# Layer 1 pairs laid out by (field, repetition), and its rows fetched in transfers of 32 and 8 fields

## The chip, the cores and the metric

The kernel runs on one core of one Trainium2 chip. The metric is the device time of one execution in microseconds (us). A core has five engines that run their own instruction streams and meet at semaphores: TensorE (PE in the profile, its weight loads PEld), VectorE (DVE), ScalarE (ACT), GpSimd (POOL) and SyncE (SP), which here only issues transfers. Transfers issued by SP, ACT and POOL are carried out by 16 DMA engines.

## The reference

39 embedding rows of 16 numbers are looked up for each of 1024 samples and go through three layers of a compressed interaction network and a small tower:

```python
e = jnp.stack([tbl_0[ids[:, 0]], ..., tbl_38[ids[:, 38]]], axis=1)      # (1024, 39, 16)
x0 = xk = e
for idx, (W, b) in enumerate([(w0, b0), (w1, b1), (w2, b2)]):           # W: (39, 39 or 64, 128)
    z = jnp.einsum('bhd,bkd,hks->bsd', x0, xk, W) + b[None, :, None]
    z = relu(z)                                                         # (1024, 128, 16)
    if idx != 2:
        xk = z[:, :64, :]
        direct.append(z[:, 64:, :])
    else:
        direct.append(z)
logit = jnp.sum(jnp.concatenate(direct, axis=1), axis=-1)               # (1024, 256)
h = relu(concatenate([logit, dense_ctx], axis=1) @ W_top1 + b_top1)     # 512
h = relu(h @ W_top2 + b_top2)                                           # 256
y = h @ W_top3                                                          # 1
```

## The kernel before

The batch is cut into 32 tiles of 32 samples; a tile has 512 columns (32 samples of 16 dimensions) and is 2 KiB wide in float32. The sum over pairs (h, k) of a layer is a matmul whose contraction runs over pairs: VectorE multiplies a left factor (rows of x0, copied by ScalarE into PSUM as `x0_slice`) with a right factor, and TensorE sums the products with the weights, accumulating in one PSUM bank per layer.

Layer 1 (index 0 in the code) uses the symmetry of its pairs: 40 padded fields are paired with the field `delta` places further on, for `delta` from 0 to 20, 21 rotations. 120 partitions hold 3 rotations of all 40 fields and 7 chunks hold the rest, so `x0_rot` is 120 partitions by 7 chunks by 512 columns. The partition is `r * 40 + h`, and chunk c of it holds rotation 3c + r. The left factor `x0_left` holds the field h itself in each of these partitions. The chunks form two groups, g = 0 with 4 chunks and g = 1 with 3. Each group has a product of its own, made by `product(s, 0, g)` at L523 and summed by `whole` at L372.

The looked up rows reach DRAM by `save_x0(t)`: ten indirect gathers by GpSimd into `gathered`, then two writes to `x0_dram` (60 rows per tile: 40 fields and the first 20 again, so that a rotation is a plain offset). `rotate_x0(t)` reads them back with one transfer for the left factor (L254, 240 KiB) and three per group for `x0_rot` (L260, 320 KiB each for group 0 and 240 KiB for group 1). `spread_x0` reads five slices of 256 KiB for the left factors of layers 2 and 3 (L267). After layer 1 of a tile, ScalarE writes half of its result (64 rows, 128 KiB, L661) to DRAM and SyncE spreads it over 128 partitions as `x1_spread` (L274, 1 MiB in runs of 8 KiB, each row eight times); the same happens after layer 2 with `x2_spread` (L281).

The layers are pipelined: step s of the main loop does layer 1 of tile s, layer 2 of tile s - 1 and layer 3 of tile s - 2. There is no planner; each engine's order is written out by hand, and SyncE's is `rotate_x0(s + 1)`, `spread_x0(s, (0, 1))`, `spread_x1(s)`, `save_x0(s + 2)`, `spread_x0(s, (2, 3, 4))`, `spread_x2(s - 1)`. Before the loop it does `save_x0(0)`, `rotate_x0(0)` and `save_x0(1)`. Layers 2 and 3 split most products into a high and a low part of reduced precision: ScalarE makes the high part (L625, L633), GpSimd or VectorE the low part (L329, L540), and TensorE multiplies these at L384 to L416. Layer 1 is done in full float32.

Of the kernel before, what the change touches and what calls it, by code (L numbers as in the profile page):

```python
# [21 lines left out]
COLS = BT * DIM  # L22
# [4 lines left out]
PADDED = 40  # L27
FETCHES = PADDED // QUAD
FETCH_SLOTS = 4


DELTAS = PADDED // 2 + 1
REP0 = 3
ROWS0 = REP0 * PADDED
CH0 = DELTAS // REP0
SAVED_ROWS = PADDED + PADDED // 2


R, C = 8, 16
# [26 lines left out]
def chunks_of(layer, g):  # L66
    return range(WIDTH * g, min(WIDTH * g + WIDTH, CH0 if layer == 0 else NI * NJ))


def there(s, layer):  # L70
    return 0 <= s - layer < TILES
# [46 lines left out]
def count(at):  # L118

    return at[0] - at[1] + 1  # L120


def count_half(at, half):
    return HALVES * (at[0] - at[1]) + half + 1


def build(nc, table, ids, bases, w0a, w0b, w1, w2, w1s, w2s, biases, dense_t, wt1, wt1d, wt2, wt3, out):
    ctx = ExitStack()
    with ctx:
        def sb(name, shape, dt=F32):  # L130
            return ctx.enter_context(nc.sbuf_tensor(name, shape, dt))
# [4 lines left out]
        def sem(name):  # L136
            return ctx.enter_context(nc.semaphore(name))
# [16 lines left out]
        x0_left = sb("x0_left", [ROWS0, COLS])  # L154
        x0_rot = sb("x0_rot", [ROWS0, CH0, COLS])
# [43 lines left out]
        left_landed = sem("left_landed")  # L199
        rot_landed = [sem(f"rot{g}_landed") for g in range(GROUPS[0])]  # L200
# [28 lines left out]

        x0_dram = nc.dram_tensor("x0_dram", (TILES, SAVED_ROWS, COLS), F32, kind="Internal")  # L230
        x1_dram = nc.dram_tensor("x1_dram", (TILES, HALF, COLS), F32, kind="Internal")
# [4 lines left out]
        @block.sync  # L236
        def _(sp):
            def save_x0(t):

                slot = t % FETCH_SLOTS  # L240
                sp.wait_ge(rows_gathered[slot], 16 * FETCHES * (t // FETCH_SLOTS + 1))
                for first, n in ((0, FETCHES), (PADDED, FETCHES // 2)):
                    dst = bass.AP(x0_dram, (t * SAVED_ROWS + first) * COLS,
                                  [[DIM, P], [QUAD * COLS, n], [1, DIM]])
                    sp.dma_start(dst, gathered[:, slot, 0:n, :]).then_inc(x0_saved[t % 2], 16)

            def rotate_x0(t):
                sp.wait_ge(x0_saved[t % 2], 32 * (t // 2 + 1))
                for g in range(GROUPS[0]):
                    if t > 0:  # L250
                        sp.wait_ge(made[0, g], t)
                    if g == 0:
                        src = bass.AP(x0_dram, t * SAVED_ROWS * COLS, [[0, REP0], [COLS, PADDED], [1, COLS]])
                        sp.dma_start(x0_left[:], src).then_inc(left_landed, 16)  # L254
                    c0, n = chunks_of(0, g)[0], len(chunks_of(0, g))
                    for r in range(REP0):
                        rows = slice(r * PADDED, (r + 1) * PADDED)
                        src = bass.AP(x0_dram, (t * SAVED_ROWS + REP0 * c0 + r) * COLS,
                                      [[COLS, PADDED], [REP0 * COLS, n], [1, COLS]])
                        sp.dma_start(x0_rot[rows, c0:c0 + n, :], src).then_inc(rot_landed[g], 16)  # L260

            def spread_x0(t, slices):
                for i in slices:
                    if t >= 2:
                        sp.wait_ge(slice_made, SLICE_NUMBER[t, 2, i] + 1)
                    src = bass.AP(x0_dram, (t * SAVED_ROWS + i) * COLS, [[0, C], [NI * COLS, R], [1, COLS]])
                    sp.dma_start(x0_spread[:, t % 2, i, :], src).then_inc(slice_landed[t % 2][i], 16)  # L267

            def spread_x1(t):
                if t > 0:  # L270
                    sp.wait_ge(half_made[1, 4], HALVES * t)
                sp.wait_ge(x1_saved, 16 * (t + 1))
                src = bass.AP(x1_dram, t * HALF * COLS, [[NJ * COLS, C], [0, R], [1, NJ * COLS]])
                sp.dma_start(x1_spread[:].rearrange("p j n -> p (j n)"), src).then_inc(x1_landed, 16)  # L274

            def spread_x2(t):
                if t > 0:
                    sp.wait_ge(half_made[2, 2], HALVES * t)
                sp.wait_ge(x2_saved, 16 * (t + 1))
                src = bass.AP(x2_dram, t * HALF * COLS, [[NJ * COLS, C], [0, R], [1, NJ * COLS]])  # L280
                sp.dma_start(x2_spread[:].rearrange("p j n -> p (j n)"), src).then_inc(x2_landed, 16)  # L281

            sp.dma_start(idx[:], ids).then_inc(ids_landed, 16)
            sp.dma_start(base_sb, bases).then_inc(ids_landed, 16)
            sp.dma_start(w0_sb[:], w0a).then_inc(w0_landed, 16)
            sp.dma_start(w0b_sb, w0b).then_inc(w0_landed, 16)
            save_x0(0)
            rotate_x0(0)
            save_x0(1)
            for s in range(TILES + 2):  # L290
                if s + 1 < TILES:
                    rotate_x0(s + 1)
                if s < TILES:
                    spread_x0(s, (0, 1))
                    spread_x1(s)
                if s + 2 < TILES:
                    save_x0(s + 2)
                if s < TILES:
                    spread_x0(s, (2, 3, 4))
                if 0 <= s - 1 < TILES:  # L300
                    spread_x2(s - 1)
                b = s // TOP_TILES
                if s % TOP_TILES == 4 and 2 <= b < TOPS:
                    sp.wait_ge(h1_done, 2 * (b - 1))
                    sp.dma_start(dense_sb[:, b % 2, :], dense_t[:, b * TOP_N:(b + 1) * TOP_N]).then_inc(
                        dense_landed[b % 2], 16)
            sp.wait_ge(out_written, 16 * TOPS)
# [194 lines left out]
        def _(dve):  # L502
            def factors(s, layer, g, chunks):

                if layer == 0:
                    dve.wait_ge(rot_landed[g], 16 * REP0 * (s + 1))
                    rows, right = ROWS0, x0_rot[:, chunks[0]:chunks[-1] + 1, :]
                else:
                    dve.wait_ge((x1_landed, x2_landed)[layer - 1], 16 * (s - layer + 1))
                    j = chunks[0] % NJ  # L510
                    rows, right = P, (x1_spread, x2_spread)[layer - 1][:, j:j + len(chunks), :]
                at = (s, layer, g if layer else 0)
                dve.wait_ge(slice_made, SLICE_NUMBER[at] + 1)
                bank = SLICE_BANK[at]
                return x0_slice[0:rows, bank:bank + 1, :].to_broadcast([rows, len(chunks), COLS]), right

            def product(s, layer, g):
                if there(s, layer):
                    held, chunks, slot = PROD_HELD[s, layer, g], chunks_of(layer, g), PROD_SLOT[s, layer, g]
                    if held is not None:  # L520
                        dve.wait_ge((lo_made if held[1:] in BY_POOL else used)[held[1:]], count(held))
                    left, right = factors(s, layer, g, chunks)
                    nc.vector.tensor_tensor(prod[0:ROWS0 if layer == 0 else P, slot, 0:len(chunks), :],  # L523
                                            left, right, ALU.mult).then_inc(made[layer, g], 1)
# [73 lines left out]
        def _(act):  # L598
            def take_slice(s, layer, g):
                if there(s, layer):  # L600
                    at, t = (s, layer, g), s - layer
                    bank, held = SLICE_BANK[at], SLICE_HELD[at]
                    if layer == 0:
                        act.wait_ge(left_landed, 16 * (t + 1))
                    else:
                        act.wait_ge(slice_landed[t % 2][g], 16 * (t // 2 + 1))
                    if held is not None:
                        if held[1:] in BY_VECTOR:
                            act.wait_ge(half_made[held[1:]], count_half(held, HALVES - 1))
                        else:  # L610
                            act.wait_ge(made[0, 1] if held[1] == 0 else made[held[1:]], count(held))
                    if layer == 0:
                        nc.scalar.copy(x0_slice[0:ROWS0, bank, :], x0_left[:]).then_inc(slice_made, 1)
                    else:
                        nc.scalar.copy(x0_slice[:, bank, :], x0_spread[:, t % 2, g, :]).then_inc(slice_made, 1)  # L615
# [199 lines left out]
```

## Time and profile before

| | |
|---|---|
| median of 3 runs | 1269.5 us (1267.48 to 1269.75) |
| profiled execution | 1271.87 us, of which the span is 1270.0 us |
| TensorE busy | 1193.6 us (94%), 4208 matmuls |
| VectorE busy | 1104.7 us (87%), 740 instructions |
| GpSimd busy | 1048.9 us (83%) |
| ScalarE busy | 795.0 us (63%) |
| DMA | 144762 packets, 192.75 MB, mean 152 GB/s |

Times in the trace count from the start of the span. A group of instructions is named by its line in the kernel, its engine, its operation and `out<-in`. "Idle before" an instruction is followed by what ended it. The chain of work that ended last is followed back from the last instruction, at each step to what released it.

### The profile page before, as it was taken

To read this page: it belongs to the slowest core of one execution; us is meant where nothing else is said; L and a number is where in the kernel's file an instruction comes from. 1 tells how busy PE (TensorE), PEld (TensorE's weight loads), DVE (VectorE), ACT (ScalarE), POOL (GpSimd) and SP (SyncE) were. 2 spreads that over 40 slices of the span, in tenths; PEclk is the share of its full clock that TensorE was granted. 3 is DMA by queue.
4 is the path that set the end of the run, shared out by engine and by line. 5 is a ranking of instruction groups with operands and counts; after the bars stand their busy time and mean duration, and the time that the engine had idled before them with its cause. 6 is when DMAs were issued, how large, how long until landed. Compare 5 with 4: busy or idle time off the path is not lost.

```text
span 1270.0 us, 12989 instructions
## 1 busy us (share of the span) xinstructions
PE 1193.6 (94%) x4208; PEld 795.7 (63%) x4208; DVE 1104.7 (87%) x740; ACT 795.0 (63%) x895; POOL 1048.9 (83%) x484
## 2 busy tenths in 40 slices
PE   0479999999999999999999999999999999999968
PEld 0146666666666666766666666666666666766745
DVE  1169999999999898999999989899999998899960
ACT  1147667666767667576666666666677656666741
POOL 6658999999999888898999988888999989566741
PEclk9789999999999999999999999999999999999987
DMA  6778766777776766667677666667667766663310
GB/s 192 159 168 194 166 168 158 178 165 166 165 164 160 171 151 151 147 158 168 157 176 161 167 159 144 146 152 180 159 161 172 172 145 149 150 163 86 83 38 0
DMA packets 144762, 192.75 MB, mean 152 GB/s; under 512 B 74738, under 2 KB 80182, under 8 KB 136246
## 3 DMA queue, kind: packets, MB, share of 16 engines
q1 hardware_dynamic: 128078, 177.15, 59.1%
q10 hardware_dynamic: 6376, 12.14, 3.6%
q0 software_dynamic: 10240, 2.64, 2.0%
q8 instruction: 33, 0.54, 0.2%
q14 instruction: 35, 0.29, 0.1%
HBM read 179.55 MB, written 12.32 MB: 151 GB/s over the span
## 4 chain that ended last, share of the span: by engine, by line
PE 89%; DMA 5%; DVE 3%; issue 2%; ACT 1%; POOL 1%; SPq 0%; DVEq 0%; ACTq 0%
PE z L372 31%; PE z L384 11%; PE z L386 11%; PE z L396 11%; PE z L405 7%; PE z L416 7%; PE z L407 7%; DVE prod L523 2%; DMA x_spread<-x_dram 2%; PE z L432 1%; PE z L443 1%; DMA x_dram<-x 1%; DMA x_rot<-x_dram 1%; PE z L434 1%; POOL gathered L318 1%
## 5 line engine op out<-in xcount | busy, mean ns | idle before, releaser
L329 POOL TENSOR_TENSOR lo<-prod,hi 128x2048 fp32r<-128x2048 f32 x160 | 740.8, 4630 | 112.7 <-ACT hi L625 73.7
L523 DVE TENSOR_TENSOR prod<-x_slice,x_spread 128x2048 f32<-128x2048 f32 x224 | 511.5, 2283 | 73.7 <-ACT x_slice L615 56.8
L372 PE MATMUL z<-prod,w_sb 128*128 128x512 f32 (+1 forms) x960 | 438.1, 598 | 51.4 <-DVE prod L523 51.4
L625 ACT CAST hi<-prod 128x2048 fp32r<-128x2048 f32 x160 | 305.0, 1906 | 130.3 <-DVE prod L523 129.4
L318 POOL DMA_INDIRECT gathered<-table,idx x320 | 307.9, 962 | 81.0 <-issue 66.7
L372 PEld LDWEIGHTS z<-prod,w_sb 128*128 128x128 f32 (+1 forms) x960 | 183.8, 192 | 236.3 <-issue 225.0
L384 PE MATMUL z<-hi,w_lo 128*128 128x512 f32 x640 | 257.3, 402 | 18.2 <-ACT hi L625 18.2
L386 PE MATMUL z<-hi,w_hi 128*128 128x512 f32 x640 | 255.3, 399 | 0.0
L540 DVE TENSOR_TENSOR half_lo<-half_prod,half_hi 128x1024 fp32r<-128x1024 f32 x192 | 233.5, 1216 | 15.8 <-ACT half_hi L633 13.9
L633 ACT CAST half_hi<-half_prod 128x1024 fp32r<-128x1024 f32 x192 | 194.6, 1013 | 78.8 <-DVE half_prod L532 72.9
L532 DVE TENSOR_TENSOR half_prod<-x_slice,x_spread 128x1024 f32<-128x1024 f32 x192 | 235.2, 1225 | 1.3
L615 ACT COPY x_slice<-x_spread 128x512 f32<-128x512 f32 x320 | 188.0, 588 | 26.6 <-DMA x_spread<-x_dram 12.6
L396 PE MATMUL z<-lo,w_hi 128*128 128x512 f32 x640 | 187.2, 414 | 0.4 <-POOL lo L329 0.4
L405 PE MATMUL z<-half_hi,w_lo 128*128 128x512 f32 x384 | 177.3, 462 | 0.0
L523 DVE TENSOR_TENSOR prod<-x_slice,x_rot 120x2048 f32<-120x2048 f32 x64 | 129.0, 2015 | 31.5 <-DMA x_rot<-x_dram 31.5
L384 PEld LDWEIGHTS z<-hi,w_lo 128*128 128x128 f32 x640 | 121.5, 190 | 53.4 <-issue 16.7
L407 PE MATMUL z<-half_hi,w_hi 128*128 128x512 f32 x384 | 151.6, 395 | 0.0
L396 PEld LDWEIGHTS z<-lo,w_hi 128*128 128x128 f32 x640 | 120.2, 188 | 41.5 <-issue 14.4
L386 PEld LDWEIGHTS z<-hi,w_hi 128*128 128x128 f32 x640 | 121.7, 190 | 28.9
L416 PE MATMUL z<-half_lo,w_hi 128*128 128x512 f32 x384 | 133.4, 428 | 0.1
L416 PEld LDWEIGHTS z<-half_lo,w_hi 128*128 128x128 f32 x384 | 72.2, 188 | 30.2 <-issue 14.8
L407 PEld LDWEIGHTS z<-half_hi,w_hi 128*128 128x128 f32 x384 | 72.3, 188 | 29.6 <-issue 15.1
(26 smaller groups left out, 354.7 us busy)
## 6 DMA issues: line engine op xcount, KB each, us to landing
x_spread<-x_dram SPq DMA_DIRECT2D x64, 1024.0 KB, 7.3
x_spread<-x_dram SPq DMA_DIRECT2D x160, 256.0 KB, 5.7
x_rot<-x_dram SPq DMA_DIRECT2D x96, 320.0 KB
x_rot<-x_dram SPq DMA_DIRECT2D x96, 240.0 KB
x_dram<-x ACTq DMA_DIRECT2D x64, 128.0 KB, 6.1
x_left<-x_dram SPq DMA_DIRECT2D x32, 240.0 KB
gathered<-table,idx POOLq DMA_INDIRECT x320
x_dram<-gathered SPq DMA_DIRECT2D x32, 80.0 KB
```

The lines of the kernel that those rows point to most:

```text
L318: pool.indirect_dma_start(gathered[:, slot, k, :], None, table, bass.IndirectOffsetOnAxis(idx[:, t * FETCHES + k:t * FETCHES + k + 1], 0)) ...
L329: nc.gpsimd.tensor_tensor(lo[:, slot], prod[:, PROD_SLOT[at]], hi[:, slot], ALU.subtract).then_inc(lo_made[layer, g], 1)
L372: mm = nc.tensor.matmul(z[layer][:], w, prod[0:rows, slot, k, :], start=(start and k == 0), stop=(stop and c == chunks[-1]))
L384: nc.tensor.matmul(z[layer][:], w_lo[layer][:, n, :], hi[:, slot, k, :], start=(start and k == 0), stop=False)
L386: mm = nc.tensor.matmul(z[layer][:], w_hi[layer][:, n, :], hi[:, slot, k, :], start=False, stop=False)
L396: mm = nc.tensor.matmul(z[layer][:], w_hi[layer][:, n, :], lo[:, slot, k, :], start=False, stop=(stop and k == WIDTH - 1))
L405: nc.tensor.matmul(z[layer][:], w_lo[layer][:, n, :], half_hi[:, half, k, :], start=False, stop=False)
L407: mm = nc.tensor.matmul(z[layer][:], w_hi[layer][:, n, :], half_hi[:, half, k, :], start=False, stop=False)
L416: mm = nc.tensor.matmul(z[layer][:], w_hi[layer][:, n, :], half_lo[:, half, k, :], start=False, stop=(stop and k == WIDE - 1))
L523: nc.vector.tensor_tensor(prod[0:ROWS0 if layer == 0 else P, slot, 0:len(chunks), :], left, right, ALU.mult).then_inc(made[layer, g], 1)
L532: nc.vector.tensor_tensor(half_prod[:], left, right, ALU.mult).then_inc(half_made[layer, g], 1)
L625: nc.scalar.copy(hi[:, slot], prod[:, PROD_SLOT[at]]).then_inc(hi_made[layer, g], 1)
```

## The change

The partition of a layer 1 pair becomes `h * 3 + r`, and its chunks follow each other: chunk c of repetition r holds rotation 7r + c instead of 3c + r. So a partition's chunks of one group are consecutive rows of `x0_dram`, one run of 8 or 6 KiB instead of four or three runs of 2 KiB. The left factor and each group of the rotated rows are fetched in two transfers, one for fields 0 to 31 (96 partitions) and one for fields 32 to 39 (24 partitions), where there was one transfer for the left factor and three per group. The outermost count of the sources is then 32 or 8, where it was 3 (left factor) and 40 (rotations). The waits count two transfers each, and the weights are laid out to match.

```diff
+FIELD_PARTS = ((0, 32), (32, 8))
...
                 for g in range(GROUPS[0]):
                     if t > 0:
                         sp.wait_ge(made[0, g], t)
-                    if g == 0:
-                        src = bass.AP(x0_dram, t * SAVED_ROWS * COLS, [[0, REP0], [COLS, PADDED], [1, COLS]])
-                        sp.dma_start(x0_left[:], src).then_inc(left_landed, 16)
                     c0, n = chunks_of(0, g)[0], len(chunks_of(0, g))
-                    for r in range(REP0):
-                        rows = slice(r * PADDED, (r + 1) * PADDED)
-                        src = bass.AP(x0_dram, (t * SAVED_ROWS + REP0 * c0 + r) * COLS,
-                                      [[COLS, PADDED], [REP0 * COLS, n], [1, COLS]])
-                        sp.dma_start(x0_rot[rows, c0:c0 + n, :], src).then_inc(rot_landed[g], 16)
+                    for h, m in FIELD_PARTS:
+                        rows = slice(h * REP0, (h + m) * REP0)
+                        if g == 0:
+                            src = bass.AP(x0_dram, (t * SAVED_ROWS + h) * COLS, [[COLS, m], [0, REP0], [1, COLS]])
+                            sp.dma_start(x0_left[rows, :], src).then_inc(left_landed, 16)
+                        src = bass.AP(x0_dram, (t * SAVED_ROWS + h + c0) * COLS,
+                                      [[COLS, m], [CH0 * COLS, REP0], [1, n * COLS]])
+                        sp.dma_start(x0_rot[rows, c0:c0 + n, :].rearrange("p c n -> p (c n)"), src).then_inc(
+                            rot_landed[g], 16)
...
-                    dve.wait_ge(rot_landed[g], 16 * REP0 * (s + 1))
+                    dve.wait_ge(rot_landed[g], 16 * len(FIELD_PARTS) * (s + 1))
...
-                        act.wait_ge(left_landed, 16 * (t + 1))
+                        act.wait_ge(left_landed, 16 * len(FIELD_PARTS) * (t + 1))
...
-        c, r = divmod(delta, REP0)
+        r, c = divmod(delta, CH0)
...
-                w0a[r * PADDED + h, c] = w0[h, k]
+                w0a[h * REP0 + r, c] = w0[h, k]
                 if delta:
-                    w0b[r * PADDED + h, c] = w0[k, h]
+                    w0b[h * REP0 + r, c] = w0[k, h]
```

## Rows read from the trace of the kernel before

**Rows 1.** Windows, mid-run: busy (count) PE, PEld, DVE, ACT, POOL; PEclk, DMA, GB/s

```profile
600.00:1150.00 550.00, 550.00 (x1974) 368.99 (x1973) 513.65 (x345) 369.07 (x420) 472.79 (x207) 1.00 0.68 159
```

**Rows 2.** The chain that ended last: start us, us, what

```profile
25.86 11.59 DMA x_rot<-x_dram
37.54 2.30 DVE prod L523
39.98 8.02 PE z L372 x14
48.73 7.21 DMA x_dram<-x
...
79.71 5.83 DMA x_dram<-x
85.60 4.51 DMA x_spread<-x_dram
...
93.21 2.30 DVE prod L523
...
97.57 0.47 PE z L384
...
605.60 2.58 PE z L372 x6
...
640.89 2.58 PE z L372 x6
...
1181.37 0.48 PE z L416 x2
```

**Rows 3.** Waits from 20 to 100 us: in total, times, longest

```profile
PE z L372 <- DVE prod L523: 51.4, 3, 40.0
```

**Rows 4.** SyncE's issues in the first 45 us: start us, us

```profile
24.07 0.83 SPq L254 DMA_DIRECT2D x_left<-x_dram  x1
...
38.22 1.06 SPq L245 DMA_DIRECT2D x_dram<-gathered  x2
41.81 0.72 SPq L254 DMA_DIRECT2D x_left<-x_dram  x1
```

**Rows 5.** Timeline of ScalarE (first row) and VectorE while the pipeline fills

```profile
32.02 0.59 ACT L613 COPY x_slice<-x_left 120x512 f32<-120x512 f32 x1 [14.16 <-DMA x_left<-x_dram]
...
40.40 1.76 DVE L523 TENSOR_TENSOR prod<-x_slice,x_rot 120x1536 f32<-120x1536 f32 x1 [0.57 <-DMA x_rot<-x_dram]
...
65.77 2.29 DVE L523 TENSOR_TENSOR prod<-x_slice,x_spread 128x2048 f32<-128x2048 f32 x1 [7.30 <-DMA x_spread<-x_dram]
...
87.83 2.28 DVE L523 TENSOR_TENSOR prod<-x_slice,x_rot 120x2048 f32<-120x2048 f32 x1
```

**Rows 6.** Windows in the fill and the last part, columns as in rows 1

```profile
30.00:36.00 6.00, 0.00 (x0) 0.00 (x0) 0.00 (x0) 0.59 (x1) 4.48 (x6) 1.00 0.75 184
36.00:39.00 3.00, 0.00 (x0) 0.00 (x0) 1.46 (x1) 0.00 (x0) 2.30 (x3) 1.00 0.31 76
...
83.00:86.00 3.00, 3.00 (x12) 1.94 (x11) 1.70 (x2) 0.66 (x1) 2.31 (x3) 1.00 0.29 92
1217.00:1221.00 4.00, 1.32 (x5) 0.67 (x4) 0.00 (x0) 0.69 (x1) 0.45 (x1) 1.00 0.99 236
```

**Rows 7.** The chain in the last part, the last write and spread

```profile
1213.43 2.23 DMA x_dram<-x
1215.72 7.02 DMA x_spread<-x_dram
```

**Rows 8.** Mid-run: ScalarE, SyncE, VectorE timelines; DMA issues (KB, us to landing)

```profile
611.87 0.45 ACTq L661 DMA_DIRECT2D x_dram<-x  x1
...
620.28 0.51 SPq L274 DMA_DIRECT2D x_spread<-x_dram  x1
...
631.41 2.28 DVE L523 TENSOR_TENSOR prod<-x_slice,x_spread 128x2048 f32<-128x2048 f32 x1
...
x_spread<-x_dram SPq DMA_DIRECT2D x64, 1024.0 KB, 7.3
```

## Prediction

> **What bounds the kernel now.** I read the windows by stage first, then the chain that ended last, then the waits and the queues of the first 100 us. In the middle of the run TensorE is busy 550.00 of 550.00 us, and VectorE, at 513.65, has a little air [rows 1]. The chain says the same: from 97.57 to the matmuls that end at 1181.85 it is TensorE alone [rows 2]. So a step of the loop lasts as long as its matmuls (605.60 to 640.89, 35.29 us [rows 2]), and DMA, busy 0.68 of its time, is covered there. Only the stretch before 97.57, while the pipeline fills, is made of transfers: the rotated rows of tile 0 (25.86 to 37.54), VectorE and TensorE for layer 1, the write of x1 (48.73), its spread (55.96), then in the next step the second write of x1 (79.71) and spread (85.60), until the product at 93.21 lets TensorE run on for good. TensorE waited 51.4 us for three products of VectorE [rows 3], all in this stretch. The last part of the run (after 1181.85) rotates nothing any more, since the last tile's rotation is issued a step before its layer 1, so it should not move.
>
> **What does not change.** The product still reads 120 rows of 2048 and 1536 columns from x0_rot, TensorE still takes 120 rows, and the weights are only permuted to suit. All three engines keep their instructions, so the 35.29 us per step stays, and I put nothing there. Its cover: x1_spread is issued at 620.28, lands about 7.3 us later (627.6), the median of its kind, and the product that wants it starts at 631.41 [rows 8], which leaves 3.8 us. VectorE does not wait for DMA there.
>
> **What the transfers did, in KiB per DMA engine.** The old left factor has an outer count of 3, the old rotations one of 40. I read them as running on 3 and on 10 of the 16 engines, by these rows: during the bulk (30 to 36 us) the DMA share is 0.75 with the gathers in it, and at the end (36 to 39) it is 0.31 with 76 GB/s, though VectorE still waits for group 1 until 40.40 [rows 5, 6]. A few engines have a long queue while the others stand idle. Engines 0 to 2 then carry 80 KiB of left factor (120 rows of 2 KiB over 3), 96 of group 0 (three times 320 over 10) and 72 of group 1: 248 per tile. The others carry 168 or none.
> The left factor landed at 32.02 (ScalarE's copy of it starts then), group 0 at 37.54 [rows 2, 5]: 96 KiB in 5.52 us, 17.4 KiB/us. Reckoned back by 80 KiB, the flow begins at 27.4, which is 2.5 us after the end of the left factor's issue (24.07 + 0.83) [rows 4]. A check on tile 1, issued at 41.81: flow from 45.0, and 248, two slices of x0_spread (256 KiB each over 16: 32), the write of x1 (8) and x1_spread (64) make 352 KiB, 20.2 us, 65.2. The product that waits for x1_spread starts at 65.77 [rows 5]. The three-engine queue explains both waits.
>
> **After the change.** 32 fields can be shared by 16 engines and 8 by 8. Per engine of the first eight: left factor 12 + 6, group 0 48 + 24, group 1 36 + 18 KiB: 144 per tile instead of 248, and 90 instead of 176 up to the end of group 0. SyncE issues 6 transfers up to the end of group 1 instead of 7, one more of them the left factor's, the dearest (0.83 us). I put that at nothing: after them it stands waiting for the gathers until 38.22 [rows 4], and without that cover it would be some tenths of a us.
> The rate with all 16 engines at work is the unknown. Nearest in form (runs of 8 KiB, a source that repeats, 16 engines) is a lone x1_spread: 64 KiB in 7.02 us, less the 2.5, gives 14.2 KiB/us [rows 7]. From above, group 1 came at 72 KiB in 2.86 us, 25.2 [rows 2, 5], with little else in flight. The old queue did 17.4. I take 15.8, between 14.2 and 17.4.
> Step A: group 0 of tile 0 lands at 27.4 + 90/15.8 = 33.1, not 37.54: -4.4 (bounds -3.8 at 14.2, -6.5 at 25.2). The left factor has 66 KiB ahead of its last byte, 31.6, and its copy of 0.59 is done at 32.2, ahead of that. Group 1 (33.1 + 3.4, plus 1.76 of product) is there before TensorE, which takes 8.02 us for both, gets to it.
> Beside this sum stands a rule of the Trainium skill ("DMA: Bandwidth & Descriptors", Rules for kernel authors): splitting a transfer into disjoint partition ranges brings nothing, as both halves spray over all 16 engines. Were both pieces so spread, each engine would have 75 KiB and the landing would be 32.1, 1.0 us better. I keep 8 engines for the small piece, since the rows of before show unequal engines.
> Step B: the write of x1 starts at 48.73 - 4.4 = 44.3. The gathers of tile 1, which compete with the burst, gate its save at 38.22 and its left factor at 41.81 [rows 4]; I let them gain 1.2 us (bounds: nothing, 2.7 us), so rotate_x0(1) starts at 40.6 and its flow at 43.8. The busiest engines hold 144 + 32 + 8 + 64 = 248 KiB up to the end of x1_spread: 15.7 us, 59.5. By the other path (44.3, a write of 6.5, a spread of 7.3) it would be 58.1. The later one decides: 59.5 against 65.77, -6.3 in sum (bounds: 45.0 + 248/14.2 = 62.5, -3.3; and 42.2 + 5.8 + 7.0 = 55.0, -10.8).
> Step C: the second write of x1 now starts at 73.4. Before, the three engines had 8 + 48 + 248 + 32 = 336 KiB left after x1_spread (the save, three slices, rotate_x0(2), two slices), enough until 85.1; the share of 0.29 from 83 to 86 [rows 6] and the spread issued at 85.60 [rows 2] fit. After, 232 KiB last until 59.5 + 14.7 = 74.2, so the write finds the queues nearly empty. A lone write took 2.23 us [rows 7], this one 5.83: I take it to end at 76.7, -2.6, and the spread after it at 7.3 instead of 7.6, -0.3. Bounds: 0 if the write stays at 5.83, and -3.1 from above, as VectorE's own work (87.83 + 2.29 against 93.21) then ends last [rows 2, 5].
> Sum: -4.4 - 1.9 - 2.9 = **-9.2 us**. All of it reaches the end, since TensorE only follows after 97.57.
> The profiled execution took 1271.87 us for a span of 1270.0; after the change 1262.7. The median of the three runs, 1269.5, lies 2.4 lower, so I forecast **1260.3 us** for it.
>
> **Rivals.**
> *Only the first step.* The burst is shorter, but the slow rate holds, the gathers gain nothing, and the write of x1 waits in the burst as before: the bounds -3.3 and 0 of B and C, 1266.2. The write in the steady state, 8.4 us in a burst (611.87 to 620.28) [rows 8], speaks for it; the emptying queues at 83 to 86 speak against it.
> *A common ceiling, so no change.* If the source, one region of 120 rows read many times, gives only 184 GB/s (180 KiB/us, the rate from 30 to 36) [rows 6], more engines bring nothing: tile 1 and what follows it, 1920 + 512 + 128 + 1024 = 3584 KiB, need 19.9 us from 45.0, 64.9 against 65.77, and the time is 1268.6. Against it: the lone x1_spread, which also repeats its source, moved 236 GB/s [rows 6], more than this bulk.
> *Slower: long runs ahead of short transfers.* Rotated rows now travel in runs of 8 and 6 KiB, not 2. If an engine lets a whole run through before it takes one of another queue, each of the 4 runs per engine of the x1 write waits 8/17.4 = 0.46 us instead of 0.11, so 1.4 us more per write. In the fill that takes back a third of step B's gain. In the steady state it costs nothing up to the 3.8 us of air, that is until a write takes over 12.2 us instead of 8.4; beyond, each us costs up to 31 us over the 31 steps. At 12.7 us per write: +15.5 - 6.3, 1278.7. For it: the write already takes 8.4 in a burst and 2.23 alone [rows 7, 8]. Against it: the new burst (144 KiB on the fullest engine instead of 248) is over 6 us earlier, before the write has waited that long. A rule of the Trainium skill points this way ("DMA: Bandwidth & Descriptors", Queues, rings and completion order): an engine changes between queues only at the bounds of packets. Here it would cost the 1.4 us above per write, and no row of before has long and short runs of rotation to compare.
>
> **How the numbers follow.** Forecast, -6 to -13: 0.65, around 1260.3. Only the first step, -2.6 to -6: 0.18. Ceiling or another gate in the fill: 0.09. Slower: 0.07, and 0.01 for more than 13 us gained. Faster by over 0.2% (2.5 us, about what a measurement of this kernel can tell from nothing): 0.65 + 0.18 + 0.01 = 0.84; within 0.09; slower 0.07. The range goes from the fast bounds (-6.5, -10.8, -13.9, nearly all at once: 1256.0) to the slow ones of A to C (-3.3, some less for a weaker mix: 1266.6).
>
> **What the profile after would show.** Step A: the first product from x0_rot at about 33.1, the DMA share near 1 from 28 to 34, no long thin end. Step B: the product at 65.77 moved to about 59.5. Step C: the second write of x1 in about 3.3 us, the product at 93.21 moved to about 84.0, TensorE continuous from about 88.4. Steady state: 35.29 us per step, TensorE without a gap. Wrong if TensorE waits in the steady state, if the first landing of x0_rot stays above 36, or if the first step is won and lost again before 93.

## The result, and the profile after

The change made the kernel faster by 0.33%: median 1264.97 us over 14 executions against 1269.49 over 14 of the kernel before, ratio 0.9967 with a 95% interval of 0.9952 to 0.9981, so -4.2 us (-6.1 to -2.4). The forecast was 1260.3 us, -9.2. The direction was right, the size twice too large, and the time lies between the forecast and the upper end of its range.

The two profiled executions differ by more than the medians, 1271.87 against 1261.46 us. So the chain was read in several executions of each kernel. The chain of the changed kernel in its first profiled execution (start us, us, what):

```profile
24.73 6.67 DMA x_rot<-x_dram
...
31.49 2.30 DVE prod L527
...
33.93 8.44 PE z L376 x14
...
43.10 8.00 DMA x_dram<-x
51.12 7.39 DMA x_spread<-x_dram
...
77.52 6.34 DMA x_spread<-x_dram
...
85.32 2.30 DVE prod L527
```

Against [rows 2] the first product from x0_rot has moved from 37.54 to 31.49 and the product at the second x1_spread from 93.21 to 85.32. In this stretch the first write of x1 takes 8.00 us instead of 7.21, and the second write has left the chain: before the spread at 77.52 there is none. In the middle nothing has changed, as the windows say (us; busy and count of PE, PEld, DVE, ACT, POOL; granted clock, DMA share, GB/s; to compare with [rows 1]):

```profile
600.00:1150.00 550.00, 550.00 (x1974) 368.83 (x1973) 513.58 (x345) 369.83 (x419) 468.55 (x203) 1.00 0.71 157
```

SyncE's issues and VectorE's timeline of the same execution, to compare with [rows 4, 5]:

```profile
22.64 0.65 SPq L260 DMA_DIRECT2D x_left<-x_dram  x1
...
35.00 1.06 SPq L248 DMA_DIRECT2D x_dram<-gathered  x2
37.84 0.60 SPq L260 DMA_DIRECT2D x_left<-x_dram  x1
...
77.52 0.52 SPq L278 DMA_DIRECT2D x_spread<-x_dram  x1
```

```profile
58.53 2.29 DVE L527 TENSOR_TENSOR prod<-x_slice,x_spread 128x2048 f32<-128x2048 f32 x1 [9.29 <-DMA x_spread<-x_dram]
...
76.26 1.23 DVE L536 TENSOR_TENSOR half_prod<-x_slice,x_spread 128x1024 f32<-128x1024 f32 x1
```

The issue of the first left factor is where the fill of each execution really starts: 24.07 before [rows 4], 22.64 here. That is after the gathers and the save of tile 0, which the change does not touch. Landings are therefore told from that issue on. And the last half product of tile 0 from x1_spread ends at 77.49; the second x1_spread is issued at 77.52. SyncE's waits from 70 to 80 us say which of its two waits ended last (waited for: us in total, times, longest):

```profile
SPq L276 <- DMA x_dram<-x: 10.3, 1, 10.3
SPq L278 <- DVE half_prod L536: 2.1, 1, 2.1
```

The second write of x1, issued at 72.45, landed 2.9 us later, and SyncE then stood 2.1 us more until VectorE's half product was done. That half product is the last reader of the buffer which the spread overwrites.

### The profile page after: what moved, and what is told of

It reads as the page before. It is cut to its first block, busy times and chain, and to the rows that moved or that the text cites. A ratio compares the mean times of both kernels' runs of the same rounds, so it can differ in the third digit from the quotient of the medians.

```text
span 1259.6 us, 12957 instructions
## 1 busy us (share of the span) xinstructions
PE 1192.7 (95%) x4208; PEld 794.8 (63%) x4208; DVE 1104.6 (88%) x740; ACT 794.8 (63%) x895; POOL 1046.2 (83%) x484
## 4 chain that ended last, share of the span: by engine, by line
PE 87%; DMA 4%; DVE 3%; POOL 2%; issue 2%; ACT 1%; SPq 0%; DVEq 0%; ACTq 0%; POOLq 0%
PE z L376 31%; PE z L388 11%; PE z L400 11%; PE z L390 11%; PE z L409 7%; PE z L420 7%; PE z L411 7%; DVE prod L527 2%; DMA x_spread<-x_dram 2%; PE z L436 1%; POOL lo L333 1%; PE z L447 1%; POOL gathered L322 1%; PE z L438 1%; DMA x_dram<-x 1%
## 5 line engine op out<-in xcount | busy, mean ns | idle before, releaser
L400 PEld LDWEIGHTS z<-lo,w_hi 128*128 128x128 f32 x640 | 120.2, 188 | 42.0 <-issue 14.3
```

What stands on the lines that cost most here:

```text
L400: mm = nc.tensor.matmul(z[layer][:], w_hi[layer][:, n, :], lo[:, slot, k, :], start=False, stop=(stop and k == WIDTH - 1))
```

## The experiments

Each was timed beside the kernel before on the same chip. Ratios are to the kernel before, with 95% intervals. "From the left factor" means: counted from the issue of the first left factor.

**Both kernels once more.** No edit.

> The changed kernel once more, to see which of its landings repeat. If the forecast's chain is right and the small gain of the medians is a matter of which executions were profiled, the first product from x0_rot is again at 31 to 33 us, the product that waits for the first x1_spread at 58 to 60, and the spread between executions lies after that, in the second x1_spread and in how long TensorE works at the half clock after a gap. If instead the gain is real only by chance, the first landing itself moves by several us from one execution to the next.

> The kernel before once more. If its profiled execution was an ordinary one, the first product from x0_rot is at 37 to 38 us, the product at the first x1_spread at 65 to 66 and the one at the second at 93. If it was a late one (it took 1271.87 against a median of 1269.5), one of these three comes 2 to 3 us sooner, and which one shows where the executions differ. Time: ratio 1.000.

The changed kernel: 0.9960 (0.9949 to 0.9971), median 1263.77. The kernel before: 0.9993 (0.9979 to 1.0007). VectorE's timeline of the kernel before, second execution, and SyncE's issue of its left factor:

```profile
35.75 2.29 DVE L523 TENSOR_TENSOR prod<-x_slice,x_rot 120x2048 f32<-120x2048 f32 x1 [15.20 <-DMA x_rot<-x_dram]
...
63.35 2.29 DVE L523 TENSOR_TENSOR prod<-x_slice,x_spread 128x2048 f32<-128x2048 f32 x1 [7.44 <-DMA x_spread<-x_dram]
...
90.18 2.29 DVE L523 TENSOR_TENSOR prod<-x_slice,x_spread 128x2048 f32<-128x2048 f32 x1 [1.91 <-issue]
...
22.52 0.83 SPq L254 DMA_DIRECT2D x_left<-x_dram  x1
```

and the same of the changed kernel, second execution:

```profile
33.09 2.29 DVE L527 TENSOR_TENSOR prod<-x_slice,x_rot 120x2048 f32<-120x2048 f32 x1 [10.94 <-DMA x_rot<-x_dram]
...
59.72 2.29 DVE L527 TENSOR_TENSOR prod<-x_slice,x_spread 128x2048 f32<-128x2048 f32 x1 [8.82 <-DMA x_spread<-x_dram]
...
86.37 2.29 DVE L527 TENSOR_TENSOR prod<-x_slice,x_spread 128x2048 f32<-128x2048 f32 x1 [2.85 <-issue]
...
23.72 0.65 SPq L260 DMA_DIRECT2D x_left<-x_dram  x1
```

From the left factor, in the two executions of each kernel:

| | before | changed | gain (means) | forecast |
|---|---|---|---|---|
| first product from x0_rot | 13.47, 13.23 | 8.85, 9.37 | -4.2 | -4.4 |
| product at the first x1_spread | 41.70, 40.83 | 35.89, 36.00 | -5.3 | -6.3 |
| product at the second x1_spread | 69.14, 67.66 | 62.68, 62.65 | -5.7 | -9.2 |

So the real gain of the fill is 5 to 6 us, and the last of the three steps brought next to nothing. The first pair of profiled executions shows 10.4 in the span: 1.4 from the earlier issue of the left factor, 7.6 from there to the same step in the middle of the run (3.8 in the second pair), and 1.3 in the last part of the run (119.4 against 118.1 us from the last start of layer 1 to the end). Counted from the left factor, each landing repeats within 1.5 us.

**The left factor alone, by field.** Against the kernel before:

```diff
-sp.dma_start(x0_left[:], src).then_inc(left_landed, 16)      # source [[0, 3], [COLS, 40], [1, COLS]]
+for r in range(REP0):                                        # source [[COLS, 40], [1, COLS]]
+    sp.dma_start(x0_left[r * PADDED:(r + 1) * PADDED, :], src).then_inc(left_landed, 16)
```

> The kernel before, with the left factor in three transfers of 40 fields in place of one whose outer count is 3. Theory (three engines carry the left factor, ten the rotations): the fullest engine has 24 KiB of left factor instead of 80 up to the end of group 0, 120 instead of 176 KiB, so the first product from x0_rot comes at 27.4 + 120/17.4 = 34.3 us instead of 37.5, about -3 us, less 1 us for two more issues; the product at the first x1_spread some 3 us sooner. Rival (all engines already share both transfers): no change but the two issues, 38 to 39 us.

```profile
32.76 2.29 DVE L524 TENSOR_TENSOR prod<-x_slice,x_rot 120x2048 f32<-120x2048 f32 x1 [11.99 <-DMA x_rot<-x_dram]
```

The first product from x0_rot comes 10.05 us after the left factor's issue (22.71 to 32.76), -3.3, about as the queue theory says; the one at the first x1_spread 38.73 after it, -2.5. The time: 0.9997 (0.9982 to 1.0012). The three-engine left factor was a real wait. In the profiled execution 2.1 us of its removal are left in the middle of the run; the medians show no gain, though their interval just reaches that far (-2.3 us). Why so little of it shows at the end stays open.

**One part of 40 fields.** Against the changed kernel:

```diff
-FIELD_PARTS = ((0, 32), (32, 8))
+FIELD_PARTS = ((0, 40),)
```

> The changed kernel with one transfer of 40 fields where it has 32 and 8: long runs, and ten engines by the theory, for the left factor too. Fullest engine 24 + 96 = 120 KiB up to the end of group 0, as in the kernel with the left factor by field. Theory (what counts is the queue of the fullest engine): landing at 33 to 35 us, and two thirds of the gain of the full change. Rival (the length of the runs is what helps): lands with the changed kernel, at 31 to 32. Rival (long runs hurt short transfers): the first write of x1 takes over 9 us and the product at the first x1_spread is later than with the left factor by field.

```profile
31.74 2.29 DVE L527 TENSOR_TENSOR prod<-x_slice,x_rot 120x2048 f32<-120x2048 f32 x1 [11.41 <-DMA x_rot<-x_dram]
...
60.61 2.29 DVE L527 TENSOR_TENSOR prod<-x_slice,x_spread 128x2048 f32<-128x2048 f32 x1 [8.58 <-DMA x_spread<-x_dram]
```

8.10 us to the first product (23.64 to 31.74), sooner than with 32 and 8 fields; ratio 0.9961 (0.9943 to 0.9980), as the changed kernel. By these readings the split into 32 and 8 does not help the first landing, and the times do not tell the two apart. It does help the next step: the product at the first x1_spread comes at 36.97 us here and at 35.89 and 36.00 with the split, because the spread itself takes 10.3 us behind tile 1's rows instead of 7.4. There the prediction's count of KiB on the fullest engine (on its reading 192 per tile here, 144 with the split) still orders the two kernels.

**Long runs in transfers of 40 partitions.** Against the left factor by field, partition `r * 40 + h` kept, chunks behind each other:

```diff
-src = bass.AP(x0_dram, (t * SAVED_ROWS + REP0 * c0 + r) * COLS, [[COLS, PADDED], [REP0 * COLS, n], [1, COLS]])
+src = bass.AP(x0_dram, (t * SAVED_ROWS + CH0 * r + c0) * COLS, [[COLS, PADDED], [1, n * COLS]])
```

> The kernel with the left factor by field (three transfers of 40), and now the chunks of a partition behind each other, so that each of its three rotations is one run of 8 or 6 KiB: the same transfers and the same ten engines as there, only the runs are longer. Theory formed after the first runs (long runs carry the gain, the number of engines does not): x0_rot 8 us after the issue of the left factor instead of 10.05, the product at the first x1_spread 37 us after it instead of 38.7, time with the changed kernel, ratio 0.996. The forecast's theory (the fullest engine's KiB decide): no change against the left factor by field, ratio 0.9997.

```profile
35.38 2.29 DVE L525 TENSOR_TENSOR prod<-x_slice,x_rot 120x2048 f32<-120x2048 f32 x1 [15.23 <-DMA x_rot<-x_dram]
```

11.86 us to the first product (23.52 to 35.38), 1.8 later than with short runs in this one execution of each; ratio 0.9981 (0.9970 to 0.9992), between the two values expected, and its interval overlaps that of the left factor by field (0.9982 to 1.0012). Both theories missed.

**Short runs in transfers of 120 partitions.** Against the kernel with one part of 40 fields:

```diff
-sp.dma_start(x0_rot[rows, c0:c0 + n, :].rearrange("p c n -> p (c n)"), src)      # one per group, runs of 8 or 6 KiB
+for c in range(c0, c0 + n):                                                      # one per chunk, runs of 2 KiB
+    src = bass.AP(x0_dram, (t * SAVED_ROWS + h + c) * COLS, [[COLS, m], [CH0 * COLS, REP0], [1, COLS]])
+    sp.dma_start(x0_rot[rows, c, :], src).then_inc(rot_landed[g], 16)
```

> The kernel with long runs in one part (fields 0 to 39), but x0_rot fetched by one transfer per chunk, so all runs are 2 KiB and every transfer still spreads over all 120 partitions: four for group 0, three for group 1. Theory (how many partitions a transfer is spread over sets the rate, not the length of the runs nor the number of engines): the DMA moves 230 to 255 GB/s in the burst of tile 0 and x0_rot lands 9 to 9.5 us after the issue of the left factor (8.1 with long runs, plus three issues), ratio 0.996 to 0.997. Rival (long runs set the rate): 180 to 195 GB/s, 10 us or later, ratio 0.998 or more.

```profile
31.82 2.29 DVE L527 TENSOR_TENSOR prod<-x_slice,x_rot 120x2048 f32<-120x2048 f32 x1 [11.21 <-DMA x_rot<-x_dram]
```

9.00 us to the first product (22.82 to 31.82) and ratio 0.9952 (0.9938 to 0.9966), with runs as short as before the change and five issues up to the end of group 0. The closest kernel, left factor by field, has the same runs of 2 KiB, the same outer count of 40 and six issues; its interval (0.9982 to 1.0012) does not touch this one. The windows from 27 to 31 us, inside the burst of tile 0, of five kernels in this order: changed (32 and 8 fields, long runs), one part of 40 (long), one transfer per chunk (short), left factor by field (three times 40 partitions, short), the same with long runs:

```profile
27.00:31.00 4.00, 0.00 (x0) 0.00 (x0) 0.00 (x0) 0.59 (x1) 3.08 (x4) 1.00 1.00 206
```

```profile
27.00:31.00 4.00, 0.00 (x0) 0.00 (x0) 0.00 (x0) 0.59 (x1) 3.09 (x4) 1.00 0.68 251
```

```profile
27.00:31.00 4.00, 0.00 (x0) 0.00 (x0) 0.00 (x0) 0.15 (x1) 3.09 (x4) 1.00 0.77 216
```

```profile
27.00:31.00 4.00, 0.00 (x0) 0.00 (x0) 0.00 (x0) 0.47 (x1) 3.09 (x4) 1.00 0.75 188
```

```profile
27.00:31.00 4.00, 0.00 (x0) 0.00 (x0) 0.00 (x0) 0.19 (x1) 3.04 (x4) 1.00 0.73 185
```

The last two numbers are DMA share and GB/s. Transfers over 40 partitions move 185 to 188 GB/s with either length of run, transfers over all 120 partitions 216 and 251, and the pair over 96 and 24 partitions 206. The kernels do not start their fill at the same time, so I also took the windows from 4 to 8 us after each kernel's own left factor. The order is the same: 249 and 262 GB/s in two kernels with one part, 216 with one transfer per chunk, 207 to 215 in five executions with 32 and 8 fields, 189 and 176 over 40 partitions, and 172 to 191 in three executions with the transfers of the kernel before. With 32 and 8 fields all engines are busy (share 1.00) and move less, 206, than 0.68 of them with one part, 251. So the layout (field, repetition), which lets one transfer cover all 120 partitions, carries most of the gain, and the number of engines does not set the first landing. Longer runs raise the rate only there (216 to 251), and no difference of the times shows it. The Trainium skill has a rule for this ("SBUF — State Buffer", Door 1: The DMA port swizzle): the rate depends on how many of the 16 SBUF ports the partitions reach, and partitions 0 to 63 reach only 8. By its map of ports I estimate that the old transfers of 40 partitions reached 8 to 10. The rates above (185 and 188 GB/s against 216 and 251) agree in direction. A kernel that varies the ports alone was not run.

**TensorE kept busy.** Against the changed kernel, matmuls of no use in its gaps, 6 before the second step, 9 and 2 inside the next two:

```diff
+def keep_busy(n):
+    for _ in range(n):
+        nc.tensor.matmul(z[2][:], w_sb[1][:, 0, :], w_sb[1][:].rearrange("p c n -> p (c n)"), start=True, stop=True)
 whole(s, 0, 0, start=True)
+keep_busy({1: 9, 2: 2}.get(s, 0))
...
 whole(s, 0, 1, stop=True)
+keep_busy(6 if s == 0 else 0)
```

> The changed kernel with 6, 9 and 2 matmuls of no use in the three gaps of TensorE in the fill (into a bank that is not in use yet). Theory (part of the gain is given back when TensorE comes out of a gap at 1.2 GHz, most of all after the gap that ends near 90 us): granted clock 1.0 in the 5 us after that gap, 1 to 2 us sooner after it, ratio to before 0.9945 to 0.9955. Rival (the clock there costs nothing, as TensorE waits for GpSimd's low parts anyway): ratio 0.996 as the changed kernel. If the added matmuls reach past a gap, the time is worse.

Ratio 0.9961 (0.9947 to 0.9975), the changed kernel's. Windows from 90 to 95 us, the changed kernel's first and second execution and this one:

```profile
90.00:95.00 5.00, 5.00 (x18) 3.10 (x17) 5.00 (x4) 3.86 (x5) 4.85 (x2) 1.00 1.04 231
```

```profile
90.00:95.00 5.00, 4.26 (x10) 3.12 (x11) 5.00 (x5) 3.86 (x5) 4.26 (x1) 0.66 0.99 232
```

```profile
90.00:95.00 5.00, 4.93 (x16) 3.12 (x17) 5.00 (x4) 3.86 (x5) 4.79 (x2) 1.00 1.02 215
```

The granted clock after the gap is at the lower level for part of the window in the changed kernel's second execution (0.66 on average), but 1.00 in its first, as here, so these windows alone show no effect of the edit. The mean over the whole run does: 0.988 or 0.989 in all six executions of this kernel, 0.981 to 0.985 in the fourteen of the changed one. The medians do not tell the kernels apart. So the clock in these gaps is not where the missing gain went.

**Slices early.** Against the changed kernel:

```diff
 rotate_x0(0)
+spread_x0(0, range(NI))
 save_x0(1)
...
-spread_x0(s, (0, 1))
+spread_x0(s, (0, 1) if s else ())
...
-spread_x0(s, (2, 3, 4))
+spread_x0(s, (2, 3, 4) if s else ())
```

> The changed kernel with all five slices of x0_spread of tile 0 issued right behind rotate_x0(0), into the stretch from 33 to 39 us in which the DMA engines are nearly idle. Theory of step B (the first write of x1 and its spread wait in a burst): 512 KiB leave the burst of tile 1, the write takes 5 to 6 us instead of 8, the product at the first x1_spread comes 2 to 3 us sooner, and all of it reaches the end but what the second spread gives back; ratio 0.994 to 0.995. Rival (the write is slow for another reason than what is queued): it stays at 8 us and the ratio at 0.996.

Ratio 0.9981 (0.9969 to 0.9993): probably worse than the changed kernel, though the intervals touch. SyncE's issues:

```profile
23.46 0.65 SPq L260 DMA_DIRECT2D x_left<-x_dram  x1
...
39.75 1.04 SPq L248 DMA_DIRECT2D x_dram<-gathered  x2
43.40 0.58 SPq L260 DMA_DIRECT2D x_left<-x_dram  x1
...
47.49 0.56 SPq L278 DMA_DIRECT2D x_spread<-x_dram  x1
```

The write of x1, issued at 44.06, has landed by 47.49, in 3.4 us instead of 8, as it now goes ahead of the burst of tile 1. But the gathers of tile 1 are held up by the slices: counted from the left factor, their save is issued at 16.3 instead of 12.4 us, the burst of tile 1 starts at 19.9 instead of 15.2, and x1_spread, now behind it, is there at 38.5 (at 61.98) instead of 36.0. This is the coupling that step B has between the gathers and the burst, stronger than it was put there. The stretch from 33 to 39 us, in which the DMA engines looked idle, was room that the gathers needed.

**No wait for the buffer.** Against the changed kernel: the x1_spread of tile 1 goes to a second buffer, the room of `wt1_sb` and `wt2_sb`, whose loads move behind its last use (not shown):

```diff
 def spread_x1(t):
-    if t > 0:
-        sp.wait_ge(half_made[1, 4], HALVES * t)
+    if t > 1:
+        sp.wait_ge(half_made[1, 4], HALVES * (t if t > 2 else 1))
     sp.wait_ge(x1_saved, 16 * (t + 1))
```

> The changed kernel with a second buffer for the x1_spread of tile 1 (the room of two weights of the tower, which are loaded later), so that it need not wait for the last half product of tile 0. Theory (step C failed because the spread waits at L274 for that buffer and not for the write): the second spread is issued at the landing of its write, 1 to 2 us sooner than 77.5, the product that waits for it comes 1 to 2 us sooner, ratio 0.995. Rival (the write itself takes 5 us, as the trace seems to say): issued at the same time, ratio 0.996.

Median 1260.92, ratio 0.9944 (0.9923 to 0.9965). ScalarE's second write of x1, the spread behind it, the product that waits:

```profile
72.43 0.45 ACTq L674 DMA_DIRECT2D x_dram<-x  x1
...
75.24 0.51 SPq L282 DMA_DIRECT2D spare<-x_dram  x1
...
82.83 2.29 DVE L536 TENSOR_TENSOR prod<-x_slice,spare 128x2048 f32<-128x2048 f32 x1 [0.35 <-issue]
```

The write is over 2.8 us after its issue, and the product comes 61.06 us after the left factor (21.77) instead of 62.67. Counted from the product at the first x1_spread (58.50), it comes after 24.33 us; that was 27.14 before the change and 26.72 after it (means of two). The medians alone do not show the buffer's gain on this kernel, since the interval overlaps the changed kernel's.

**The same in the kernel before.** The same edit.

> The kernel before, with the second buffer for the x1_spread of tile 1. There the write of x1 lands at about the time of the last half product. Theory (the wait for the buffer only took the place of the wait for the write once the queues were shorter): the spread is issued with the landing of the write as before, no change beyond 1 us, ratio 0.9990 to 1.000. Rival (the buffer was the bound in the kernel before as well): the same gain as in the changed kernel, some 3 us, ratio 0.9975.

Ratio 0.9998 (0.9987 to 1.0009): nothing. There the write of x1 (78.18, landed 5.7 us later) ended 0.6 us behind the last half product, and the product at the second x1_spread comes 67.58 us after the left factor, as in the kernel before. At this place of the fill the buffer became a bound only when the write got shorter.

**Combined.** The second buffer with TensorE kept busy, and with one part of 40 fields.

> The changed kernel with the second buffer and the matmuls of no use in TensorE's gaps. If the clock takes back a part of what the fill gains, this shows a smaller spread between executions than the second buffer alone (1254.6 to 1267.8) and a lower median, 1258 to 1260, ratio 0.992 to 0.993. If not, ratio 0.9944 as with the buffer alone.

> The changed kernel with the second buffer and one part of 40 fields in place of 32 and 8. One part alone equalled the changed kernel in time, with a first landing 0.7 us sooner and a write of x1 that is not slower. So the same as with the second buffer alone within the interval, 0.994; if the part of 8 fields on few engines costs in the burst of every tile, 0.5 us better.

0.9936 (0.9920 to 0.9952), median 1262.24, the low median was not reached; and 0.9901 (0.9875 to 0.9927), median 1259.11 over six executions that lie between 1252.34 and 1265.76. The second beats both kernels and is the best found. It also beats one part of 40 fields without the buffer (0.9943 to 0.9980), which is the clearest sign in the times that the buffer's wait cost something. That it beats the second buffer alone (0.9944) is not shown, as the intervals just overlap. Its profiled execution was its slowest, with the product at the second x1_spread only 61.99 us after the left factor. Its three fastest executions (1252.34, 1252.34 and 1256.95) had a mean granted clock of 0.985 to 0.989, the other three (1261.27 to 1265.76) 0.981 or 0.982. Why some executions are granted more stays open.

## Why the prediction was half right

The step that failed is C, the second x1_spread: forecast -2.9 us, measured -0.4. Step B gave -1.1 us instead of -1.9, and step A was right in size.

What bounds the kernel: right. TensorE sets the middle before and after: from the same step in the middle to the last start of layer 1 both kernels take 516.6 us, and the gain is in the fill.

Step A, the landing of x0_rot: -4.2 measured against -4.4. The size was right, a part of the reason was not. That the left factor sits on few engines and delays what is behind it holds (3.3 us sooner when it is spread). That 32 and 8 fields are better here because they use all 16 engines does not: one part of 40 lands sooner with fewer engines busy. So the close agreement of A is partly luck: the rate of 15.8 KiB/us and engine was chosen between two rows of before, without the partitions in mind. The lone x1_spread, one of the two, covers all 128 partitions, which may be why it was a good guide; that is not shown.

Step B, the first x1_spread: -5.3 in sum against -6.3. The queue of the fullest engine no longer decided it, as the sum had it, but the other path, the write and then the spread: 43.10, 8.00 us of write and 7.39 of spread make 58.5. The spread had taken 9.79 and 8.99 before; 7.3 is the median of its kind over the run. The term that was mis-sized is the write of x1: 8.00 and 7.93 us, not 6.5. It now starts 5.3 and 5.1 us after tile 1's left factor is issued, before 6.9 and 7.1, so it meets more of tile 1's burst; with the burst behind it, in the kernel with early slices, it took 3.4. The gathers of tile 1 gained 1.7 us (their save is issued 12.4 and 12.8 us after the left factor, before 14.2 and 14.3), against the 1.2 taken.

Step C, the second x1_spread, is the step that failed: "so the write finds the queues nearly empty ... -2.6, and the spread after it at 7.3 instead of 7.6, -0.3". The write did find them nearly empty and landed after 2.9 us, even sooner than forecast. But `spread_x1` also waits, at L271 of the kernel before, for VectorE's last half product from the buffer, and this ended at 77.49, where the write had landed at 75.3. Two rows of the kernel before, the half product in the fill and SyncE's wait for it over the whole run:

```profile
83.51 1.23 DVE L532 TENSOR_TENSOR half_prod<-x_slice,x_spread 128x1024 f32<-128x1024 f32 x1
```

```profile
SPq L274 <- DVE half_prod L532: 67.3, 30, 4.7
```

Before, that product ended at 84.74 and the write at 85.60, so the room was 0.9 us, not 2.9 (82.32 and 82.70, 0.4, in the second execution). The second row says that VectorE's half product, and not the write, released this spread 30 times in the run. I bounded the step by VectorE's product that comes next and put the wait in front of the spread at nothing, though the code and these rows show it. The spread itself did not get shorter either: from its issue to the product 7.8 and 7.7 us, before 7.6 and 7.5. Measured for the whole step: -0.4.

With the buffer's wait gone, step C comes to -2.8 in the one execution profiled, against -2.9 forecast, and the product at the second x1_spread to -7.3 in all. The median reaches 0.9944, or -7.1 us (-9.8 to -4.4) on 1268.60. So the buffer's wait accounts for the failed step; what is then still missing to -9.2 lies in steps A and B, which in that execution ended 9.57 and 36.73 us after the left factor (-3.8, and -4.5 in sum).

All of it reaches the end: about. 602.30 and 603.43 us after the left factor TensorE begins the same step in the middle of the run, before 609.94 and 607.24, so -5.7. The medians say -4.2 and -5.1 (the second from the ratio 0.9960), and their intervals include -5.7.

The rivals: "only the first step" came nearest in time (1266.2), with the right half of the reason for B; its write of 8 us or so is what was measured in the fill, but the row it was taken from was misread. From 612 to 621 us SyncE's last wait was again the buffer's, not the write's:

```profile
SPq L274 <- DVE half_prod L532: 2.1, 1, 2.1
```

The write issued at 611.87 landed after 6.2 us, not 8.4. The medians of all 64 writes, from the pages of the kernel before and of the changed kernel (us to landing):

```profile
x_dram<-x ACTq DMA_DIRECT2D x64, 128.0 KB, 6.1
```

```profile
x_dram<-x ACTq DMA_DIRECT2D x64, 128.0 KB, 4.2
```

"Long runs ahead of short transfers" therefore did not happen: in the middle of the run the write got shorter, not 1.4 us longer, and in the fill it took 8.95 us with short runs (left factor by field, 44.23 to 53.18), as long as with long ones. "A common ceiling" was wrong as worded, since the rate from 27 to 31 us rose from 176 and 188 GB/s in the kernel before to 206 and 213.

## What to carry to other kernels

When a transfer on the path gets shorter, list every wait that its consumer has, buffers included, and price the gain by the second latest of them; here that was 0.9 us of 2.9, and the trace of the kernel before names that wait. The time between two issues is not the duration of the transfer between them, when the second issue has another wait. In this kernel, laying the rows out so that one transfer covers all the partitions came before counting engines or run lengths. And count a fill's landings from a common event in several executions: the single pair of profiles overstated this gain by a factor of two.

## What was not expected of the hardware

The executions of one kernel spread over 3 to 13 us. In most kernels the faster executions are those with a higher mean granted clock: in the second set of the kernel before, the four at 0.984 to 0.988 took 1263.38 to 1266.45 us, the eight at 0.980 to 0.983 1266.72 to 1270.11. That the clock is the cause is not shown. A part of the spread lies in the last part of the run. From the last start of layer 1 to the end of the span it took 116.7 us in the profiled execution of the long runs in transfers of 40 partitions and 122.3 in that of the second buffer with TensorE kept busy, with the same matmuls. In that part TensorE has gaps, and the granted clock changes between 0.5 and 1.0 at different places (windows of these two kernels in that order):

```profile
1200.00:1225.00 25.00, 15.99 (x56) 10.65 (x55) 14.53 (x10) 10.20 (x12) 10.26 (x3) 0.82 0.21 48
...
1225.00:1270.00 45.00, 30.30 (x96) 18.96 (x94) 10.77 (x9) 10.42 (x14) 11.42 (x3) 0.86 0.00 0
```

```profile
1200.00:1225.00 25.00, 14.25 (x43) 9.88 (x42) 13.81 (x10) 11.09 (x14) 13.29 (x3) 0.66 0.21 48
...
1225.00:1270.00 45.00, 29.52 (x84) 18.08 (x82) 4.21 (x4) 6.46 (x10) 5.06 (x2) 0.80 0.00 0
```

1.0 is TensorE's level of 2.4 GHz and 0.5 that of 1.2. A kernel that starts its fill a little sooner can meet the lower level at a worse place of its end; whether that is what widens the executions of the combined kernels was not tried.
